# Adding the routed tokens' delta by a one-hot matmul in PSUM instead of an indirect DMA with add

## What was changed

The indirect DMAs that added `delta` to rows of the output in HBM are gone, with their row numbers (`rows_at`, one column of the `frope` table) and their semaphores. In their place each batch of phase 1 also transposes its eight one-hot tiles on PE and stores them as bf16 on ScalarE (`onehotT`). In phase 3 ScalarE converts a batch's one-hot to float32 (`ohT`, in the place of `rot`), and a fifth matmul for each output tile, `ohT` against `delta`, accumulates into the same PSUM bank as the output projection. The SyncE wait for `rows_ready` ahead of the first load of `xn` in phase 3 is removed with the semaphore.

```diff
-FT_W = 4 * (FD // 2) + 1
+FT_W = 4 * (FD // 2)
...
-        rows_at = keep.f(B).bitcast(mybir.dt.int32)
+        onehotT = keep.h(B, T)
...
-        rot = p3.f(T)
+        ohT = p3.f(T)
+        rot = ohT
...
-            sp.wait_ge(rows_ready, B)
             sp.wait_ge(hT_ps, 2 * ST)
             sp.dma_start(xn, x_v[0, :, :, :]).then_inc(xb_in, 16)
...
-            for b in range(B):
-                pool.tensor_scalar(rows_at[:, b:b + 1], tabsel[:, b, FT_W - 1:FT_W], float(b * T), None, ALU.add).then_inc(rows_ready, 1)
-            pool.wait_ge(rows_ready, B)
             pool.wait_ge(delta_done, ST)
-
-            def add_delta(b):
-
-                for i in range(SLOTS):
-                    wait_apart(pool, out_done[i], b * 16 + 16)
-                pool.indirect_dma_start(out=out_rows, out_offset=bass.IndirectOffsetOnAxis(ap=rows_at[:, b:b + 1], axis=0),
-                                        in_=delta[:, b, :], in_offset=None, compute_op=ALU.add).then_inc(delta_out, 16)
...
             outputs(B - 1)
-            for b in range(B):
-                add_delta(b)
-            pool.wait_ge(delta_out, 16 * B)
...
+                act.wait_ge(p1_gather_ps, b * 3 + 3)
+                act.activation(onehotT[:, bass.ds(b, 1), :].rearrange("p b t -> p (b t)"),
+                               psum[:, 5:7, :].rearrange("p a n -> p (a n)"), ACT.Copy).then_inc(p1_gathered, 1)
...
-            def output(b, t):
+            def output(b, t, made):

                 if t == 0:
+
+                    act.wait_ge(roped_ready, made * NT)
+                    act.activation(ohT, onehotT[:, bass.ds(b, 1), :].rearrange("p b t -> p (b t)"), ACT.Copy).then_inc(oh_ready, 1)
                     act.wait_ge(scale_ready, b * 2 + 2)
                     act.wait_ge(shift_ready, b * 2 + 2)
...
                 for t in range(NT):
                     last = pe.matmul(psum[:, 4, 0:FT_W + 1], onehot[:, t, :], tab[:, t, :], start=(t == 0), stop=(t == NT - 1))
+                last.then_inc(p1_gather_ps, 1)
+                for t in range(NT):
+                    last = pe.transpose(psum[:, 5 + t // 4, (t % 4) * P:(t % 4 + 1) * P], onehot[:, t, :], ident)
                 last.then_inc(p1_gather_ps, 1)
...
                 for g in range(NG):
-                    last = pe.matmul(bank, oT[:, g, t * P:(t + 1) * P], w_out[:, g, :], start=(g == 0), stop=(g == NG - 1))
-                    if g == NG - 1:
-                        last.then_inc(y_ps, 1)
+                    pe.matmul(bank, oT[:, g, t * P:(t + 1) * P], w_out[:, g, :], start=(g == 0), stop=False)
                     for u in beside[g:g + 1]:
                         user(b + 1, 0, *u)
+                if t == 0:
+                    pe.wait_ge(oh_ready, b + 1)
+                pe.matmul(bank, ohT[:, t * P:(t + 1) * P], delta[:, bass.ds(b, 1), :].rearrange("p b d -> p (b d)"), start=False, stop=True).then_inc(y_ps, 1)
```

More of the change, by code:

```diff
@@ L40, in build @@
     x_v = x_d.rearrange("b (t p) d -> b p t d", p=P)
-    out_rows = out_d.rearrange("b t d -> (b t) d")
     out_v = out_d.rearrange("b (t p) d -> b p t d", p=P)
@@ L352, in build @@
         xr_ready = sem("xr_ready")
-        rows_ready = sem("rows_ready")
-        delta_out = sem("delta_out")
+        oh_ready = sem("oh_ready")
         y_ps = sem("y_ps")
@@ L664, in gathered @@
             def gathered(b, last):
-                act.wait_ge(p1_gather_ps, b * 2 + 1)
+                act.wait_ge(p1_gather_ps, b * 3 + 1)
                 act.activation(xsel[:, bass.ds(b, 1), :].rearrange("p b d -> p (b d)"), psum[:, 3, :], ACT.Copy).then_inc(p1_gathered, 1)
@@ L668, in gathered @@
                     score_row(b + 1)
-                act.wait_ge(p1_gather_ps, b * 2 + 2)
+                act.wait_ge(p1_gather_ps, b * 3 + 2)
                 act.activation(tabsel[:, bass.ds(b, 1), :].rearrange("p b d -> p (b d)"), psum[:, 4, 0:FT_W + 1], ACT.Copy).then_inc(p1_gathered, 1)
+                act.wait_ge(p1_gather_ps, b * 3 + 3)
+                act.activation(onehotT[:, bass.ds(b, 1), :].rearrange("p b t -> p (b t)"),
+                               psum[:, 5:7, :].rearrange("p a n -> p (a n)"), ACT.Copy).then_inc(p1_gathered, 1)
             score_row(0)
@@ L675, in _ @@
             gathered(B - 1, True)
-            act.wait_ge(p1_gathered, 2 * B + 1)
+            act.wait_ge(p1_gathered, 3 * B + 1)
             act.activation(egate, tabsel[:, :, FT_W], ACT.Exp, scale=-1.0).then_inc(gate_1, 1)
@@ L828, in batch @@
                     if not first:
-                        output(b - 1, t)
+                        output(b - 1, t, b + 1)
                     if t == 0:
@@ L857, in _ @@
             for t in range(NT):
-                output(B - 1, t)
+                output(B - 1, t, B)
         @block.tensor
@@ L884, in gather @@
                 pe.wait_ge(p1_onehot, b + 1)
-                pe.wait_ge(p1_gathered, b * 2 + 1)
+                pe.wait_ge(p1_gathered, b * 3 + 1)
                 for t in range(NT):
@@ L905, in turn_h @@
                     last.then_inc(hT_ps, 1)
-            pe.wait_ge(p1_gathered, 2 * B + 1)
+            pe.wait_ge(p1_gathered, 3 * B + 1)
             turn_h(0)
@@ L1264, in select @@
                 dve.tensor_scalar(chosen, rank, float(SEL), None, ALU.is_lt).then_inc(p1_chosen, 1)
-                dve.wait_ge(p1_gathered, b * 2 + 1)
+                dve.wait_ge(p1_gathered, b * 3 + 1)
                 dve.tensor_copy(tab[:, :, FT_W], s_col)
@@ L1301, in low_h @@
                     dve.tensor_tensor(hS[1][:, :, part], psum[:, t, :].rearrange("p (k n) -> p k n", k=KD), hS[0][:, :, part].bitcast(f32), ALU.subtract).then_inc(h_lo, 1)
-            dve.wait_ge(p1_gathered, 2 * B)
+            dve.wait_ge(p1_gathered, 3 * B - 2 + 1)
             dve.wait_ge(f_const_in, 80)
@@ L1634, in shape_constants @@
     c, sn = angles(FD)
-    frope = np.concatenate([c, c, sn, -sn, np.arange(T, dtype=np.float32)[:, None]], 1)
+    frope = np.concatenate([c, c, sn, -sn], 1)
     return {"const": const, "rope": rope, "frope": frope}
```

## What the kernel has to compute

```python
xn = _layernorm(x, axis=-1)
x = x + attn(xn) + ffn(xn)

# attn: qkv projection, per-head rms norm of q and k, rotary embedding,
#       causal softmax over 16 heads of 32, output projection with w_out

# ffn, with k = T // 8 = 128 tokens of each batch
scores = jnp.einsum('btd,d->bt', hidden_states, w_router)
_, idx = jax.lax.top_k(scores, k)
idx = jnp.sort(idx, axis=-1)
sel = hidden_states[b, idx]
x = sel.reshape(S, D)                 # S = 512 chosen tokens of all batches
x1 = x + attention_over_the_chosen(x) # wq, wk, wv, wo, causal over S
processed = x1 + mlp(x1)
gated = gate * processed + (1.0 - gate) * x
output = hidden_states.at[b, idx].set(gated.reshape(B, k, D))
```

## Baseline

| | us |
|---|---|
| median of 3 runs | 1943.93 |
| lowest and highest run | 1940.39, 1944.93 |
| the profiled execution's own time | 1943.93 |
| its span in the trace | 1942.2 |
| TensorE (PE) busy | 1735.0 (89%) |
| VectorE (DVE) busy | 1225.2 (63%) |
| ScalarE (ACT) busy | 747.6 (38%) |
| GpSimd (POOL) busy | 601.9 (31%) |
| share of the chain that ended last | PE 70%, DVE 11%, ACT 7%, issue 7% |

### One profiled run, no edit

How to read it: one execution, slowest core, us unless ns; L and a number is a source line. 1 busy time by engine, 2 the same in 40 slices (tenths; PEclk the granted TensorE clock), 3 DMA queues, 4 the chain that set the end, 5 groups by cost and what they waited for, 6 DMA issues and landing times.

```text
span 1942.2 us, 31282 instructions
## 1 busy us (share of the span) xinstructions
PE 1735.0 (89%) x8921; PEld 955.9 (49%) x8921; DVE 1225.2 (63%) x2797; ACT 747.6 (38%) x1674; POOL 601.9 (31%) x759
## 2 busy tenths in 40 slices
PE   0647999998996979999989999898999999899997
PEld 0425767665884435554435444343544444454442
DVE  6985656566983456777355777545677734567781
ACT  0002333332221125665214666412466631256652
POOL 1112010103441653331562323165233226413321
PEclk9877999998997988999999999999999999999999
DMA  7100112105322000000111000101000010100003
GB/s 254 51 1 22 34 32 65 33 12 179 97 70 87 0 1 2 2 2 2 44 34 53 2 2 2 46 1 55 34 2 2 2 45 1 65 23 2 2 2 109
DMA packets 56267, 71.47 MB, mean 37 GB/s; under 512 B 2745, under 2 KB 32113, under 8 KB 56113
## 3 DMA queue, kind: packets, MB, share of 16 engines
q1 hardware_dynamic: 55120, 67.20, 10.4%
q0 software_dynamic: 992, 2.40, 0.6%
HBM read 59.88 MB, written 9.44 MB: 36 GB/s over the span
## 4 chain that ended last, share of the span: by engine, by line
PE 70%; DVE 11%; ACT 7%; issue 7%; POOL 2%; DMA 1%; DVEq 0%; ACTq 0%; POOLq 0%; SPq 0%
PE psum L1148 13%; PE psum L1182 12%; PE psum L1086 9%; PE psum L1124 6%; PE psum L1104 5%; PE psum L1021 4%; PE psum L932 3%; PE psum L998 3%; ACT arena L848 3%; PE psum L1079 2%; PE psum L1029 2%; PE psum L942 2%; PE psum L976 2%; DVE arena L1496 2%; ACT k_stack L782 2%
## 5 line engine op out<-in xcount | busy, mean ns | idle before, releaser
L848 ACT ACTIVATE arena<-psum 128x512 f32<-128x512 f32 (+3 forms) x768 | 333.4, 488 | 239.2 <-PE psum L1124 237.8
L1446 DVE CUSTOM_DVE_ANT_0 psum<-psum,arena 128x128 f32<-128x128 f32 (+3 forms) x512 | 261.6, 527 | 204.1 <-PE psum L1086 201.4
L1148 PE MATMUL psum<-arena 128*32 128x512 f32 (+3 forms) x3072 | 327.4, 500 | 0.0
L1086 PE MATMUL psum<-k_stack,q_stack 96*128 96x512 f32 (+3 forms) x768 | 302.6, 430 | 11.0 <-ACT k_stack L782 7.3
L634 POOL TENSOR_SCALAR_AFFINE_SELECT arena<-arena 128x256 f32<-128x256 f32 x256 | 104.4, 408 | 490.8 <-ACT arena L848 490.8
L1086 PEld LDWEIGHTS psum<-k_stack,q_stack 96*128 96x128 f32 x768 | 139.3, 191 | 218.2 <-DVE arena L1442 74.1
L1182 PE MATMUL psum<-arena 128*128 128x512 f32 x512 | 227.2, 598 | 4.4 <-ACT arena L815 3.0
L1124 PE MATMUL psum<-q_stack,k_stack 97*128 97x512 f32 (+3 forms) x768 | 217.6, 364 | 0.0
L1442 DVE TENSOR_REDUCE arena<-psum 128x1 f32<-128x512 f32 x256 | 169.0, 687 | 26.6 <-PE psum L1086 26.3
L610 POOL TENSOR_TENSOR arena<-arena 128x32 f32<-128x32 f32 x32 | 173.8, 5432 | 2.7
L1182 PEld LDWEIGHTS psum<-arena 128*128 128x128 f32 x512 | 95.0, 190 | 134.2 <-issue 112.1
(11 more groups left out here) (157 smaller groups left out, 2508.7 us busy)
## 6 DMA issues: line engine op xcount, KB each, us to landing
arena<-in_L_attn_x SPq DMA_DIRECT2D x8, 2048.0 KB, 8.4
arena<-in_L_attn_x SPq DMA_DIRECT2D x16, 512.0 KB, 5.3
out_y<-arena SPq DMA_DIRECT2D x16, 512.0 KB, 2.8
arena<-in_L_ffn_wq SPq DMA_DIRECT2D x8, 512.0 KB, 5.1
arena<-in_L_ffn_wo SPq DMA_DIRECT2D x8, 512.0 KB, 4.1
arena<-in_L_ffn_w_gate SPq DMA_DIRECT2D x16, 256.0 KB, 3.2
arena<-in_L_ffn_w_up SPq DMA_DIRECT2D x16, 256.0 KB, 3.6
arena<-in_L_ffn_w_down SPq DMA_DIRECT2D x16, 256.0 KB, 2.7
```

Source lines behind the costliest of these rows:

```text
L848: act.activation(probT[:, k % SLOTS, h, lo:CH], psum[:, (2 * k + h) % 3, lo:CH], ACT.Exp).then_inc(sc_exp, 1)
L1086: pe.matmul(psum[:, bank, 0:w], qS[p % 2][0:RH, t // 4, h * CH + t % 4 * P:h * CH + (t % 4 + 1) * P], kS[p % 2][0:RH, h, c * CH:c * CH + w ...
L1148: last = pe.matmul(psum[AD * r:AD * (r + 1), bank, lo:CH], w, probT[:, k % SLOTS, h, lo:CH], start=(j == 0), stop=(j == 4 * c + 3))
L1446: dve.tensor_tensor_reduce(psum[:, bank, 0:w], psum[:, bank, 0:w], mask[:, CH - w:CH], 1.0, past if c else -3e38, ALU.add, ALU.max, top[:, ...
```

## Measured

Slower: a run takes 0.53% more time than it did.

| | before | after |
|---|---|---|
| median, us | 1944.43 (4 runs) | 1954.75 (4 runs) |
| lowest and highest, us | 1940.39, 1945.60 | 1952.83, 1954.87 |
| span of the traced execution, us | 1942.2 | 1952.2 |
| PE busy in it, us | 1735.0 | 1766.3 |

The ratio is 1.0053, with a 95% interval of 1.0039 to 1.0067: the change makes the kernel slower by about 10 us, beyond the noise.

What follows compares the result with a forecast made beforehand. PE was taken to bound the kernel where the change acts. The terms 19 + 1 + 0 - 9.1 were summed to +11, less 1 for PE waits filled, giving 1954 us, between 1946 and 1960.

Steps and rivals of the forecast that it cites:

- a fifth matmul on PE's path: Three inner output projections: seven of eight new matmuls paid, 6.3 us each with ScalarE's conversion, +19 us in all.
- The first matmul in a wait: Each inner projection: first new matmul falls mostly into the existing wait for rotated and split q and k.
- The waits behind the projection: PE's waits behind the projection: the added work may fill them, 1 us taken off the sum.
- The end of the kernel: Last projection: eight matmuls add 6.9 us, the last indirect add's removal takes away 6.9 us, so zero.
- The load that no longer waits: Start of phase 3: first xn load goes out some 35 us earlier, VectorE's idle time goes, -9.1 us.
- Phase 1 to phase 2: After phase 1's last batch: eight transposes and a copy hold up phase 2 by an estimated 1 us.
- The rival: Inner projections: matmuls half hidden, -9 us; with the other half 1942 us; faster by over 0.3% had chance 0.06.
- The other half of it: Phase 3's start: the shorter pause also spares time at a lowered TensorE clock, -3 us.

Runs made afterwards that it cites:

- second traces: Both kernels unchanged, each run once more for another trace: 1952.42 us for the changed kernel, 1943.89 us for the one before.

## Review

### Why the prediction was right

The kernel became slower because each of 32 output tiles now has a fifth float32 matmul on PE's path: 17.2 us in the three output projections inside the kernel and 6.9 us in the last one, 24 us together. The last indirect add (6.4 us in the trace) and a removed semaphore wait (9.8 us) give back less. The forecast was 1954 us and slower; 1954.75 us was measured, 10.3 us above the kernel before. It was made of six terms.

**The main cause: a fifth matmul on PE's path.** The forecast was that seven of eight new matmuls of each inner output projection are paid in full, 7 x 0.87 = 6.1 us, with 0.2 for ScalarE, three times. Measured: +5.7 us each (45.3 to 51.0 us), +17.2 in all against 19. The mechanism held: from the first transpose of split q to the last store of the projection, PE was busy for 37.57 of 38.29 us in the changed kernel. Without the fifth matmul, and with all the rest of the one-hot work left in, the same stretches took 45.3 us again and the kernel 1926.95 us, 27.8 us less than the changed kernel. A float32 matmul with 512 columns took two records of 0.43 us. The Trainium skill, page FP8 and Floating Point Precision, section TensorE Precision Notes, says that true FP32 takes four passes through the array. The trace agrees in size, though it shows two records and not four: in the MLP, whose operands the kernel writes as fp32r, 17 matmuls of 128x512 (L1014) followed each other every 0.227 us at full clock (581.68 to 585.54), and 0.86 us is 3.8 times that.

**The first matmul in a wait.** The forecast was that the first new matmul of each inner projection falls mostly into the wait for the rotated and split q and k. In the kernel before, PE stood idle for 0.48 us there, until GpSimd had split q (1.07 and 0.95 us in the other two projections):

```profile
1347.95 1.23 DVE L1512 TENSOR_TENSOR arena<-arena 128x1024 f32<-128x1024 f32 x1
...
1352.35 0.47 PE L1079 MATMUL psum<-ident_r,stack 128*96 128x128 f32 x4 [0.48 <-POOL stack L594]
```

The timeline of the changed kernel has the new matmul there:

```profile
1344.71 1.23 DVE L1506 TENSOR_TENSOR arena<-arena 128x1024 f32<-128x1024 f32 x1
...
1346.09 1.06 ACT L794 ACTIVATE arena<-arena 128x1024 f32 x1 [9.24 <-DVE arena L1506]
...
1347.30 1.12 PE L1102 MATMUL psum<-arena 128*128 x2 [0.21 <-ACT arena L794]
...
1348.25 1.02 PE L1097 MATMUL psum<-arena 128*128 128x512 f32 x2
...
1349.12 0.47 PE L1072 MATMUL psum<-ident_r,stack 128*96 128x128 f32 x4
```

VectorE ends the rotation (L1506), ScalarE converts the one-hot (L794), PE does the new matmul (L1102) and one more of the projection, and then the first transpose of split q (L1072) comes 4.41 us after L1506 started. Before the change (L1079) it came 4.40 us after the same operation (L1512). So the conversion and the first matmul cost nothing.

**The waits behind the projection.** One microsecond was taken off for PE's waits behind the projection, which the added work may fill. Behind the last pass of each inner projection PE waits for VectorE's row maxima, before and after:

```profile
1384.43 0.27 PE L1091 MATMUL psum<-arena 128*8 128x128 f32 x1 [1.15 <-DVE arena L1446]
```

```profile
1386.89 0.27 PE L1084 MATMUL psum<-arena 128*8 128x128 f32 x1 [0.71 <-DVE arena L1440]
```

The wait is 0.44 us shorter, 1.3 us in three projections. It lies within the stretches measured above: seven matmuls are 6.1 us, less 0.44, plus 0.06 for ScalarE's conversion and PE's wait for it (45.33 against 45.27 us without the fifth matmul), and that is the 5.7.

**The end of the kernel.** The forecast was 6.9 us of matmuls added against 6.9 us of the last indirect add removed, so zero; it was +2.0 in the traces. Two parts of this term were off. Removed were 6.4 us in the trace: without the adds alone the kernel took 1938.60 us, 5.75 us less than before. Half a microsecond between the last landing and the end of the span is there anyway. And the first eight passes of the last projection ran partly at 1.2 GHz and took 5.25 us, 1.6 us more than the 3.70 that they took with the load of xn held back. Only the last add had been on the path, because it waits for the last store of the same rows. The Trainium skill, page DMA: Bandwidth & Descriptors, section Rules for kernel authors, gives the reason for such a wait: an accumulating DMA reads its destination and writes it later, and a write between is lost. The trace before agrees so far as it shows the order: store landed at 1935.32, add issued at 1936.12. No run here shows a lost write.

**The load that no longer waits.** The forecast was -9.1 us for the removed wait ahead of the first load of xn in phase 3. The stretch became 9.45 us shorter. With this load freed alone in the kernel before, it took 1934.54 us, 9.8 us less, ratio 0.9953 (0.9936 to 0.9970). So the one-hot part by itself costs more than the 10 us that were measured: with the load held back in the changed kernel, it took 1960.44 us, 16.1 us above the kernel before. The step from 1954.75 to 1960.44 is 5.7 us and not 9, although VectorE was idle for 8.96 us again; the missing 3.3 us are differences in stretches with the same instructions: 1.6 at the end of the MLP, 2.3 in the attention and 1.5 at the end of the kernel in the traces, less about 2 spread over the rest. At these places the longer trace has more time at the lower clock (0.50 against 1.00 at the end of the kernel, 0.68 against 0.83 over 10 us of the attention); why is open.

**Phase 1 to phase 2.** The forecast was +1 us for the last batch's one-hot transposes and their copy, ahead of phase 2, an estimate from no row. PE does start phase 2 later, but nothing of it is left at the phase's end. In the second traces, before and then after, the first 16 transposes of phase 2:

```profile
161.91 3.47 PE L904 MATMUL psum<-arena 128*128 128x128 f32 x16 [2.06 <-DVE arena L1294]
```

```profile
162.94 2.55 PE L897 MATMUL psum<-arena 128*128 128x128 f32 x16 [1.20 <-ACT arena L656]
```

They start 1.03 us later and end 0.11 us later (165.38 and 165.49): the pause before them was 1.20 us instead of 2.06, and all ran faster. In the first traces they still end 0.90 us later (165.44 and 166.34). The last MLP weight load went out at 566.18 to 568.38 us in the four traces without the one-hot transposes and at 566.40 to 567.28 in the four with them. The term should have been near zero. The medians agree: the early load alone (-9.8) and the adds left out alone (-5.75) make 1928.8 us, and the changed kernel without its fifth matmul, which has both and all the one-hot preparation, took 1926.95. No cost of the preparation shows.

**The sum.** The forecast was 19 + 1 + 0 - 9.1 - 1 = +10. The traces have 17.2 in the inner projections, +2.0 at the end, -9.45 at the load, and +0.25 in all the rest (-1.18, -0.43 and +1.86), +10.0 together. The inner term and the 1 us for waits, 18 us together, stand against 17.2. The phase 1 term was 1 us too high and the end 2 us too low, and +1.86 us in the attention, which no term forecast, stood against -1.18 us ahead of phase 3. That these misses cancelled to within 1 us is luck; the large terms, +19 and -9.1, were close by themselves. The rival, that the matmuls would be half hidden, is out: that would have left about 10 us in the inner projections, not 17.2. The other half of it, that a shorter pause at the start of phase 3 spares time at a lowered clock, is not seen either: the stretch behind it is 0.43 us shorter, not 3.

### What to carry to other kernels

Before a scatter is turned into matmuls, price it where it sits: the indirect adds had cost 6 us because three of four ran beside other work, while 32 small float32 matmuls went into an engine that was busy for 10.00 of 10 us and cost 24. Look through a diff for the waits that vanish with the main idea. Here the best part, worth 9.8 us, was a semaphore wait ahead of a load, and it can be had alone, once the data that it also protected has another guard. When work is added to an interleaved stage, find its first wait and count what fits in it as free, and the rest in full.

### What the runs showed of the hardware that was not expected

The same instructions after the same pause do not always run at the same clock. The last 12 MLP passes took 4.6 us in five of the eight traces and 3.0 to 3.1 in the three others, after 1.83 or 1.84 us of idle PE in all; both times came in the changed kernel. The first eight passes of the last projection took 5.25 and 5.40 us in the changed kernel and 3.70 in the one with its load held, both after 2.6 us. The low pieces show a granted clock of 0.50, and each costs 1.5 to 1.8 us (a later group of eight passes takes 3.60 in the same view). After a longer pause, 5.5 us ahead of each inner projection, the clock was at the lower level every time in the changed kernel's first trace: the first eight passes took 5.28, 5.41 and 5.38 us, again with 0.50 in their first microseconds. The Trainium skill, page TensorE: Matmul & The Clock Gate, section What's actually happening, says that the clock gate has these two levels, and that the number of matmuls at the lower one at a kernel's start varies from run to run of the same kernel. The traces show such a change inside the kernel too, with 4.61 against 3.06 us. A difference of 2 or 3 us between two single traces of this kernel can be no more than this.
